# ScalarE rounds a tile's two adapters ahead of the turned scored rows, in every round

## The chip, the cores and the metric

The kernel runs on one core of a Trainium2 chip. The metric is the device time of one execution in microseconds (us). The engines are TensorE (PE in the profile; PEld is its weight load), VectorE (DVE), ScalarE (ACT), GpSimd (POOL) and SyncE (SP), which issues most of the DMAs. Each engine works off its own instructions in program order and meets the others at semaphores. Line numbers (L444) are those of the kernel before.

## The reference, cut to what matters

The input x has 64 samples of 64 rows and 1024 columns. Two layers are added to it, one after the other. Each mixes a sample's rows by a matrix of its own (layer 0) or its columns by a weight of its own (layer 1), and then applies a low-rank mixture of eight experts.

```python
# layer 0
y = einsum('bct,bcd->bdt', x, L0_cond_weights[itok_B_0_15])
result = einsum('bnd,od->bno', y, W_base) + b_base
probs = softmax(einsum('bnd,ed->bne', y, W_gate)); top 2 of 8, renormalised -> route_w
h = einsum('bnd,erd->bner', y, A0)
x = x + result + einsum('bner,eor->bno', h * route_w[..., None], B0) * SCALING
# layer 1
z = einsum('bsi,boi->bso', x, L1_cond_weight[itok_B_3_7])
scores = 8 * softmax(einsum('bsd,hd->bsh', z, Wr) + br)
low = einsum('bsd,hrd->bshr', z, A1)
x = x + 2.0 * einsum('bshr,hor,bsh->bso', low, B1, scores)
```

## The kernel before

Two samples of 64 rows make a tile of 128 rows; there are 32 tiles, and four of them lie in a ring in SBUF. Numbers that go through TensorE are held as two parts, a rounded high part and the remainder that the rounding left, so that a product is three matmuls: high by remainder, remainder by high, high by high (`product`, L271 to L275).

Before the tiles, TensorE folds layer 1's per-sample weight with the low-rank matrix and the router, for every expert in use, into `folded`. What a sample needs of it, 1024 by 136 numbers, is its *adapter*. A tile has two samples and so two adapters; they are written into one tile `adapter`, high part and remainder:

- ScalarE rounds the two adapters (`adapter_high`, L440 to L446, each a copy of 128 x 1088 numbers whose source is chosen by a register, so an address instruction stands ahead of it). It first waits for the previous tile's low product (`low_done`), which read the same buffer.
- POOL waits for both copies with one short add (`wait_col`, L764) and then subtracts, adapter by adapter, to get the remainders (`adapter_low`, L768).
- TensorE waits for both remainders and for the turned rows of the tile (`x1T`) and makes the *low product* (`make_low`, L328 to L335), in two banks, `low_ps` and `turn_ps`.

The engines run through rounds. Round r does layer 0 of tile r, layer 1 of tile r - 1 and the last adds of tile r - 2. In one round TensorE goes through: the output product of tile r - 2 (`make_out`, `out_ps`); half of the next tile's mixed rows (`turn_ps`, L286); the first group of the main products; the other half of the mixed rows; part of the second group; the turning of layer 0's result (L320); the rest of the second group; the low product of tile r - 1; the turning of layer 0's routed rows (L369); the third group; the turning of the *scored rows* `lw` (L375); and the last three products of layer 0 (`delta`). Round 32 has only layer 1 of the last tile: turning, low product, scoring, the turning of the scored rows; behind it stands the last output product.

In a round VectorE makes the remainders of what ScalarE rounded, sums the low product's parts (L629, L632), forms the scores (L641 to L659) with an exponential by ScalarE between (L462), makes the remainder of the scored rows (`lwT_low`, L671), and adds layer 0's result to the ring (`add_base`, L679). ScalarE in a round: the mixed rows' high parts (L434), the turned rows' (L453), the exponential of the routing (L457), the copies of the next mixing matrices (L426), the routed rows' (L469), the exponential of the scores (L462), the turned scored rows (`lwT_high`, L475) and the two adapters of tile r (L444). The order is written out by hand in the function `iteration` of each engine. The rounds 2 to 29 stand in a loop of four rounds, seven times; rounds 0, 1, 30, 31 and 32 are written out.

In the profile's rows a tile's name stands without its buffer number: `lwT_hi` is the rounded turned scored rows, `lwT_lo` their remainder, `adapter` the adapters' two parts, `exp` the exponentials of the scores, `neg_max` the negated maximum that the exponential takes.

Of the kernel before, what the change touches and what calls it, by code (L numbers as in the profile page):

```python
# [50 lines left out]
def build(nc, x, cond_ids, adapter_ids, w_cond, w0, bias, b0, w1, ag1, b1, br, out):  # L51
    with ExitStack() as ctx:  # L52
# [356 lines left out]
        def _(act):  # L409
# [6 lines left out]
            def cond_nos(q, r):  # L416
                return [act.value_load(ids[0:1, bass.ds(8 * q + 2 * r + b, 1)], min_val=0, max_val=CONDS - 1)
                        for b in range(2)]

            def cond(q, r, nos):  # L420

                if r >= 1 or not isinstance(q, int):
                    act.wait_ge(yT_done, 8 * q + 2 * r)
                for b, no in enumerate(nos):
                    half = slice(b * CH, (b + 1) * CH)
                    act.copy(wc[half, half], cond_table[half, bass.ds(no, 1), :].rearrange("p a n -> p (a n)")  # L426
                             ).then_inc(wc_done, 1)

            def yT_high(q, r):
                if r >= 2 or not isinstance(q, int):  # L430
                    act.wait_ge(main_done, 12 * q + 3 * (r - 2) + 3)
                for b in range(2):
                    act.wait_ge(yT_done, 8 * q + 2 * r + b + 1)
                    act.copy(yT[r % 2][:, 0, b * 512:(b + 1) * 512], turn_ps[b][:, :]).then_inc(yT_hi_done, 1)  # L434

            def adapter_nos(q, r):
                return [act.value_load(ids[0:1, bass.ds(SAMPLES + 8 * q + 2 * r + b, 1)],
                                       min_val=0, max_val=EXPERTS - 1) for b in range(2)]

            def adapter_high(q, r, nos):  # L440
                if r >= 1 or not isinstance(q, int):
                    act.wait_ge(low_done, 8 * q + 2 * r)
                for b, e in enumerate(nos):
                    act.copy(adapter[:, :, b, 0, :],  # L444
                             folded[:, bass.ds(e, 1), :, :].rearrange("p a k n -> p (a k) n")
                             ).then_inc(adapter_hi_done, 1)  # L446

            def x1T_high(q, r):
                if r >= 1 or not isinstance(q, int):
                    act.wait_ge(low_done, 8 * q + 2 * r)  # L450
                for b in range(2):
                    act.wait_ge(x1T_done, 8 * q + 2 * r + b + 1)
                    act.copy(x1T_part(b, 0), turned(b)).then_inc(x1T_hi_done, 1)  # L453

            def top_exps(q, r):
                act.wait_ge(route_step, ROUTE_STEPS * (4 * q + r) + 3)
                act.activation(top_exp[:, :], top8[:, 0:2], ACT.Exp, bias=neg_max0[:, 0:1],  # L457
                               accum_out=top_sum[:, :]).then_inc(top_exp_done, 1)

            def score_exps(q, r):  # L460
                act.wait_ge(score_step, SCORE_STEPS * (4 * q + r) + 3)
                act.activation(exp1[:, :], logits1[:, :], ACT.Exp, bias=neg_max1[:, 0:1],  # L462
                               accum_out=sum1[:, :]).then_inc(exp1_done, 1)

            def hwT_high(q, r):
                act.wait_ge(hwT_done, 4 * q + r + 1)
                if r >= 1 or not isinstance(q, int):
                    act.wait_ge(main_done, 12 * q + 3 * r)
                act.copy(hwT_hi[:, :], out_ps[0][:, 0:P]).then_inc(hwT_hi_done, 1)  # L469

            def lwT_high(q, r):
                act.wait_ge(lwT_done, 4 * q + r + 1)
                if r >= 1 or not isinstance(q, int):
                    act.wait_ge(out_done, 8 * q + 2 * r)
                act.copy(lwT_hi[:, :], low_ps[:, 0:P]).then_inc(lwT_hi_done, 1)  # L475

            def iteration(q, r, l0=True, l1=True, ahead=True, ahead2=True, loaded=None):
                if loaded:
                    nos, adapters = loaded
                if ahead2 and not loaded:  # L480
                    nos = cond_nos(q, r + 2)
                if l0 and not loaded:
                    adapters = adapter_nos(q, r)
                if ahead:
                    yT_high(q, r + 1)
                if l1:
                    x1T_high(q, r - 1)
                if l0:
                    top_exps(q, r)
                if ahead2:  # L490
                    cond(q, r + 2, nos)
                if l0:
                    hwT_high(q, r)
                if l1:
                    score_exps(q, r - 1)
                if l1:
                    lwT_high(q, r - 1)
                if l0:
                    adapter_high(q, r, adapters)

            act.wait_ge(small_landed, 64)
            act.wait_ge(const_set, 6)
# [10 lines left out]
            loaded = cond_nos(0, 2), adapter_nos(0, 0)  # L513
            act.wait_ge(unit_copied, KC * in_use + BANKS)
            iteration(0, 0, l1=False, loaded=loaded)
            iteration(0, 1)
            with act.Fori(0, (TILES - 4) // 4) as q:
                for r in range(2, 6):
                    iteration(q, r)
# [307 lines left out]
```

## Time and profile before

| | |
|---|---|
| median of 3 runs | 766.86 us (766.81 to 767.2) |
| profiled execution, its own time | 765.97 us |
| its span, first to last instruction | 763.8 us |
| granted TensorE clock, mean over the span | 0.989 |
| TensorE busy | 737.2 us (97%) |
| VectorE busy | 396.9 us (52%) |
| POOL busy | 251.0 us (33%) |
| ScalarE busy | 202.9 us (27%) |

The span is shorter than the execution's own time by what lies around the first and the last instruction. Busy shares are means over the span: the fold at its start (to about 92 us), the rounds, and the end have different limits, so the waits and the timeline have to be read for each of them. Idle time of an engine other than the one that sets the pace costs nothing by itself.

### The profile page before, as it was taken

The page shows a single profiled execution, that of the slowest core. Times are in us where ns is not written, and L with a number is a line of the kernel's source. Part 1 is how long each engine was busy: PE and PEld are TensorE (multiplying, and loading weights), DVE is VectorE, ACT ScalarE, POOL GpSimd, SP SyncE. Part 2 cuts the span into 40 slices and gives each one's busy share as a digit, 9 for nine tenths or more (in the row PEclk, how much of TensorE's full clock was granted, in tenths as well). Part 3 has the DMA queues.
Part 4 walks back from the last instruction along what each step waited for, and adds up shares of the span by engine and source line. Part 5 has one row for each costly group of instructions (what it writes and reads, how often), then busy time and mean ns, then how long its engine had stood idle before and what let it go on. Part 6 is the DMA issues. An engine that isn't in the chain of part 4 may idle for free.

```text
span 763.8 us, 14260 instructions
## 1 busy us (share of the span) xinstructions
PE 737.2 (97%) x4768; PEld 719.1 (94%) x4768; DVE 396.9 (52%) x1198; ACT 202.9 (27%) x490; POOL 251.0 (33%) x150
## 2 busy tenths in 40 slices
PE   2999999999999999999999999999999999999993
PEld 2999999999999999999999999999999999999992
DVE  2442035665556555555556665555555555566653
ACT  1111123332222232222323322222322223233220
POOL 1111043333333333333333333333333333333332
PEclk9999999999999999999999999999999999999995
DMA  9999400101111111111101111111111111011001
GB/s 330 358 397 361 151 1 30 55 32 53 56 55 55 55 55 55 55 55 55 55 31 51 35 47 55 55 55 55 55 55 55 55 55 55 34 49 44 13 28 55
DMA packets 16677, 62.16 MB, mean 81 GB/s; under 512 B 2068, under 2 KB 2068, under 8 KB 16660
## 3 DMA queue, kind: packets, MB, share of 16 engines
q1 hardware_dynamic: 15122, 55.09, 19.5%
q0 software_dynamic: 1232, 6.33, 2.3%
q10 hardware_dynamic: 306, 0.53, 0.3%
q8 instruction: 9, 0.15, 0.1%
q14 instruction: 8, 0.07, 0.0%
HBM read 45.16 MB, written 16.78 MB: 81 GB/s over the span
## 4 chain that ended last, share of the span: by engine, by line
PE 96%; DMA 1%; POOLq 1%; ACT 0%; DVE 0%; ACTq 0%; issue 0%; POOL 0%; DVEq 0%
PE main_ps L273 20%; PE main_ps L274 20%; PE main_ps L275 20%; PE main_ps L391 10%; PE turn_ps L286 8%; PE low_ps L332 4%; PE turn_ps L332 4%; PE turn_ps L320 4%; PE out_ps L273 2%; PE out_ps L274 2%; PE out_ps L275 2%; DMA ids<-in_cond_ids 1%; POOLq L52 1%; PE low_ps L375 1%; PE out_ps L369 0%
## 5 line engine op out<-in xcount | busy, mean ns | idle before, releaser
L273 PE MATMUL main_ps<-w_lo,yT 128*128 128x386 f32 (+1 forms) x768 | 271.3, 353 | 0.0
L274 PE MATMUL main_ps<-w_hi,yT 128*128 128x386 f32 (+1 forms) x768 | 260.4, 339 | 0.0
L275 PE MATMUL main_ps<-w_hi,yT 128*128 128x386 f32 (+1 forms) x768 | 260.2, 339 | 0.0
L768 POOL TENSOR_TENSOR adapter<-folded,adapter 128x1088 fp32r<-128x1088 f32 x64 | 160.5, 2529 | 18.6 <-issue 18.6
L273 PEld LDWEIGHTS main_ps<-w_lo,yT 128*128 128x128 f32 x768 | 145.2, 189 | 0.1
L274 PEld LDWEIGHTS main_ps<-w_hi,yT 128*128 128x128 f32 x768 | 145.2, 189 | 0.0
L275 PEld LDWEIGHTS main_ps<-w_hi,yT 128*128 128x128 f32 x768 | 144.5, 188 | 0.0
L764 POOL TENSOR_TENSOR wait_col<-zero_cols 128x1 f32<-128x1 f32 x32 | 6.2, 193 | 367.9 <-ACT adapter L444 367.9
L585 DVE COPY hg<-main_ps 128x136 f32<-128x136 f32 x32 | 9.6, 299 | 168.7 <-PE main_ps L275 168.7
L757 POOL TENSOR_TENSOR ring<-ring,bias_rows 128x1024 f32<-128x1024 f32 x32 | 76.3, 2384 | 52.3 <-PE turn_ps L286 46.0
L434 ACT CAST yT<-turn_ps 128x512 fp32r<-128x512 f32 x64 | 37.5, 586 | 190.8 <-PE turn_ps L286 188.6
L286 PEld LDWEIGHTS turn_ps<-wc,ring 128*128 128x128 f32 x512 | 67.8, 195 | 17.2 <-issue 14.0
L286 PE MATMUL turn_ps<-wc,ring 128*128 128x128 f32 x512 | 68.9, 279 | 14.4 <-ACT wc L426 14.0
L391 PE MATMUL main_ps<-ag_raw,stage 128*128 128x136 f32 x640 | 74.3, 279 | 0.0
L391 PEld LDWEIGHTS main_ps<-ag_raw,stage 128*128 128x128 f32 x640 | 74.2, 190 | 0.0
L444 ACT CAST adapter<-folded 128x1088 fp32r x64 | 67.5, 1105 | 0.1
L573 DVE TENSOR_TENSOR x1T<-turn_ps,x1T 128x512 fp32r<-128x512 f32 x64 | 41.2, 685 | 46.7 <-ACT x1T L453 46.7
L567 DVE TENSOR_TENSOR yT<-turn_ps,yT 128x512 fp32r<-128x512 f32 x64 | 43.9, 686 | 30.4 <-ACT yT L434 30.4
L453 ACT CAST x1T<-turn_ps 128x512 fp32r<-128x512 f32 x64 | 34.5, 591 | 54.7 <-PE turn_ps L320 54.7
L679 DVE TENSOR_TENSOR ring<-ring,main_ps 128x250 f32<-128x250 f32 (+2 forms) x96 | 46.7, 507 | 4.1 <-PE main_ps L275 4.1
L581 DVE TENSOR_TENSOR ring<-ring,out_ps 128x512 f32<-128x512 f32 x64 | 44.0, 687 | 7.1 <-PE out_ps L275 2.3
L332 PE MATMUL low_ps<-adapter,x1T 128*128 128x272 f32 x256 | 38.2, 292 | 4.4 <-POOL adapter L768 4.4
(93 smaller groups left out, 775.3 us busy)
## 6 DMA issues: line engine op xcount, KB each, us to landing
stage<-in_w SPq DMA_DIRECT2D x40, 512.0 KB, 6.4
ring<-in_x SPq DMA_DIRECT2D x32, 512.0 KB, 3.3
out<-ring SPq DMA_DIRECT2D x32, 512.0 KB, 2.6
y<-in_w POOLq DMA_DIRECT2D x5, 464.0 KB, 6.3
bias_rows<-in_w POOLq DMA_DIRECT2D x5, 464.0 KB, 6.5
ag_raw<-in_ag SPq DMA_DIRECT2D x1, 544.0 KB, 5.0
cond_table<-in_w_cond ACTq DMA_DIRECT2D x2, 256.0 KB
y<-in_b POOLq DMA_DIRECT2D x1, 512.0 KB, 6.7
```

What stands on the lines that cost most here:

```text
L273: pe.matmul(dst, st_hi, mv_lo, start=start, stop=False, skip_group_check=True)
L274: pe.matmul(dst, st_lo, mv_hi, start=False, stop=False, skip_group_check=True)
L275: return pe.matmul(dst, st_hi, mv_hi, start=False, stop=stop, skip_group_check=True)
L286: mm = pe.matmul(turn_ps[batch][:, (c % 4) * P:(c % 4 + 1) * P], ring[:, r % RING, c * P:(c + 1) * P], wc[:, :], start=True, stop=True, sk ...
L332: mm = pe.matmul(bank[:, 0:2 * HG], x1T[:, k, b, :, :].rearrange("p h n -> p (h n)"), adapter[:, k, b, :, :].rearrange("p h n -> p (h n)") ...
L391: mm = pe.matmul(main_ps[c % BANKS][:, 0:HG], stage[:, c, oc * P:(oc + 1) * P], ag1_raw[:, oc, :], start=(oc == 0), stop=(oc == KC - 1))
L444: act.copy(adapter[:, :, b, 0, :], folded[:, bass.ds(e, 1), :, :].rearrange("p a k n -> p (a k) n")).then_inc(adapter_hi_done, 1)
L567: dve.tensor_tensor(yT[r % 2][:, 1, cols], turn_ps[b][:, :], yT[r % 2][:, 0, cols], ALU.subtract).then_inc(yT_lo_done, 1)
L581: dve.tensor_tensor(row, row, out_ps[b][:, :], ALU.add).then_inc(final_done, 1)
L679: dve.tensor_tensor(row, row, main_ps[g][:, a0 - a:b - a], ALU.add).then_inc(x1_done, 1)
L757: pool.tensor_tensor(row, row, bias_rows[:, :], ALU.add).then_inc(xb_done, 1)
L768: pool.tensor_tensor(adapter[:, :, b, 1, :], folded[:, bass.ds(e, 1), :, :].rearrange("p a k n -> p (a k) n"), adapter[:, :, b, 0, :], ALU ...
```

## The change

In ScalarE's `iteration`, the call that rounds the adapters of tile r is put ahead of the call that rounds the turned scored rows of tile r - 1. Nothing else is altered, and no other engine's instructions are.

```diff
                 if l1:
                     score_exps(q, r - 1)
+                if l0:
+                    adapter_high(q, r, adapters)
                 if l1:
                     lwT_high(q, r - 1)
-                if l0:
-                    adapter_high(q, r, adapters)
```

Round 0 has no layer 1 and keeps its order, and round 32 has no adapters; so the order changes in rounds 1 to 31. ScalarE's instructions in a round of the loop, from the exponential of the scores (L462) on, with the rows that go and come marked:

```order
 L462 ACTIVATE exp,sum<-logits,neg_max 128x8
-L475 CAST lwT_hi<-low_ps 128x128
-L444 ISA
-L444 COPY adapter<-folded 128x8x136
-L444 ISA
-L444 COPY adapter<-folded 128x8x136
+L444 ISA
+L444 COPY adapter<-folded 128x8x136
+L444 ISA
+L444 COPY adapter<-folded 128x8x136
+L475 CAST lwT_hi<-low_ps 128x128
```

The copy of the scored rows (L475), which waits for TensorE, now stands behind the two casts (L444) and their address instructions (ISA) instead of ahead of them.

The last rounds, 31 and 32, on ScalarE, from the routing's exponential (L457) of round 31 to the end; before:

```order
L457 ACTIVATE top_exp,top_sum<-top,neg_max 128x2
L469 CAST hwT_hi<-out_ps 128x128
L462 ACTIVATE exp,sum<-logits,neg_max 128x8
L475 CAST lwT_hi<-low_ps 128x128
L444 ISA
L444 COPY adapter<-folded 128x8x136
L444 ISA
L444 COPY adapter<-folded 128x8x136
L453 CAST x1T<-turn_ps 128x8x64 x2
L462 ACTIVATE exp,sum<-logits,neg_max 128x8
```

and now:

```order
L457 ACTIVATE top_exp,top_sum<-top,neg_max 128x2
L469 CAST hwT_hi<-out_ps 128x128
L462 ACTIVATE exp,sum<-logits,neg_max 128x8
L444 ISA
L444 COPY adapter<-folded 128x8x136
L444 ISA
L444 COPY adapter<-folded 128x8x136
L475 CAST lwT_hi<-low_ps 128x128
L453 CAST x1T<-turn_ps 128x8x64 x2
L462 ACTIVATE exp,sum<-logits,neg_max 128x8
```

The last tile's adapters stand ahead of tile 30's scored rows; the turned rows (L453) and the exponential of round 32 keep their places behind both.

## Rows read from the trace of the kernel before

**Rows 1.** The page's part 1: busy time (share of the span) and instructions by engine.

```profile
PE 737.2 (97%) x4768; PEld 719.1 (94%) x4768; DVE 396.9 (52%) x1198; ACT 202.9 (27%) x490; POOL 251.0 (33%) x150
```

**Rows 2.** Waits of TensorE's matmuls: line waited for, us, times, longest.

```profile
...
PE low_ps L332 <- POOL adapter L768: 4.4, 1, 4.4
PE low_ps L375 <- DVE lw L659: 3.2, 1, 3.2
PE out_ps L273 <- DVE lwT_lo L671: 0.7, 1, 0.7
...
```

**Rows 3.** Timeline, middle round: start, duration (us), engine, line, operation [idle before].

```profile
329.24 0.30 ACT L462 ACTIVATE exp<-logits,neg_max 128x8 f32<-128x8 f32 x1 [1.76 <-DVE neg_max L645]
...
329.45 0.18 ACT L462 ACTIVATION_READ_ACCUMULATOR exp<-logits,neg_max 128x1 f32 x1
...
331.58 0.27 ACT L475 CAST lwT_hi<-low_ps 128x128 fp32r<-128x128 f32 x1 [1.94 <-PE low_ps L375]
...
331.74 2.11 ACT L444 CAST adapter<-folded 128x1088 fp32r x2
331.87 0.29 DVE L671 TENSOR_TENSOR lwT_lo<-low_ps,lwT_hi 128x128 fp32r<-128x128 f32 x1 [1.40 <-ACT lwT_hi L475]
...
332.61 0.19 PEld L273 LDWEIGHTS out_ps<-b_lo,lwT_hi 128*128 128x128 f32 x1
...
334.75 5.01 POOL L768 TENSOR_TENSOR adapter<-folded,adapter 128x1088 fp32r<-128x1088 f32 x2 [0.56 <-issue]
```

**Rows 4.** Timeline of the last tile's round and the low product behind it.

```profile
738.48 0.19 ACT L462 ACTIVATION_READ_ACCUMULATOR exp<-logits,neg_max 128x1 f32 x1
...
740.75 2.11 ACT L444 CAST adapter<-folded 128x1088 fp32r x2
...
741.09 1.48 DVE L679 TENSOR_TENSOR ring<-ring,main_ps 128x250 f32<-128x250 f32 x3
...
743.22 1.03 PE L320 MATMUL turn_ps<-identity,ring 128*128 128x128 f32 x8
743.66 4.92 POOL L768 TENSOR_TENSOR adapter<-folded,adapter 128x1088 fp32r<-128x1088 f32 x2 [0.47 <-issue]
...
744.52 1.29 DVE L573 TENSOR_TENSOR x1T<-turn_ps,x1T 128x512 fp32r<-128x512 f32 x2 [0.42 <-ACT x1T L453]
...
748.69 2.15 PE L332 MATMUL low_ps<-adapter,x1T 128*128 128x272 f32 x8 [4.44 <-POOL adapter L768]
```

**Rows 5.** Timeline, middle round: the low product and the negated maximum.

```profile
324.91 1.16 PE L332 MATMUL low_ps<-adapter,x1T 128*128 128x272 f32 x8
...
325.91 1.16 PE L332 MATMUL turn_ps<-adapter,x1T 128*128 128x272 f32 x8
...
329.05 0.15 DVE L645 TENSOR_SCALAR neg_max<-max 128x1 f32<-128x1 f32 x1
```

**Rows 6.** Windows: stretch, us, busy (x) per engine, granted clock, DMA share, GB/s.

```profile
747.40:747.50 0.10, 0.00 (x0) 0.00 (x0) 0.00 (x0) 0.00 (x0) 0.10 (x1) 1.00 0.00 0
...
747.60:747.70 0.10, 0.00 (x0) 0.00 (x0) 0.00 (x0) 0.00 (x0) 0.10 (x1) 0.50 0.00 0
```

**Rows 7.** Timeline of the end, behind the last tile's low product.

```profile
754.37 0.15 DVE L645 TENSOR_SCALAR neg_max<-max 128x1 f32<-128x1 f32 x1
...
755.85 0.47 PE L375 MATMUL low_ps<-identity,lw 128*128 128x128 f32 x1 [3.19 <-DVE lw L659]
...
757.00 0.79 PE L273 MATMUL out_ps<-b_lo,lwT_hi 128*128 128x512 f32 x1 [0.68 <-DVE lwT_lo L671]
...
759.97 0.69 DVE L581 TENSOR_TENSOR ring<-ring,out_ps 128x512 f32<-128x512 f32 x1 [0.59 <-PE out_ps L275]
```

**Rows 8.** Timeline, middle round: the first output matmul and the last adds.

```profile
332.78 0.40 PE L273 MATMUL out_ps<-b_lo,lwT_hi 128*128 128x512 f32 x1
...
333.68 1.39 DVE L581 TENSOR_TENSOR ring<-ring,out_ps 128x512 f32<-128x512 f32 x2
```

**Rows 9.** Timeline, middle round: the turned rows' remainders.

```profile
322.61 1.29 DVE L573 TENSOR_TENSOR x1T<-turn_ps,x1T 128x512 fp32r<-128x512 f32 x2 [1.44 <-ACT x1T L453]
```

## The prediction

> **What bounds the kernel now.** I read the share of busy time first, then TensorE's waits, then one round in the middle as a timeline, then the last round, and at the end the granted clock. TensorE is busy 97% of the span, ScalarE 27% [rows 1]: an order on ScalarE can only matter where TensorE waits for something that ScalarE started. So the list of what TensorE waits for decides. Apart from two waits before the first tile's round it has three, once each: 4.4 us for POOL's adapter remainders, 3.2 us for the scored rows, 0.7 us for the scored rows' remainder [rows 2]. All three lie after 744 us, in the round after the last tile, where the next tile's products that cover everything else are missing [rows 4, 7]. Between the first tile and there TensorE has no wait at all. The change can thus lose in each of the 31 rounds whose order it alters, and gain in the last of them alone.
>
> **The body of the loop.** In a middle round the exponential starts at 329.24 and its accumulator read ends at 329.63 (329.45 + 0.18); ScalarE then idles till 331.58, when TensorE has turned the scored rows. It rounds them, and the two adapter casts follow from 331.74, 2.11 us for the pair. They begin 0.11 us before the copy ahead of them ends (331.58 + 0.27 = 331.85) [rows 3], so an instruction in line starts about a tenth of a microsecond before the last one's end, and the address instruction ahead of each cast costs nothing visible.
>
> What is removed or added: nothing. What moves: two casts and their two address instructions, ahead of one copy. Their wait, for the previous tile's low product, is already met, as the exponential itself needs that product's sums. No DMA and no instruction of another queue moves.
>
> What it costs: the casts fit into that idle stretch. They can start at 329.63 - 0.11 = 329.52 and end at 331.63; the rounding of the scored rows, next in line, can start at 331.52, with the overlap, or at 331.63 without; it started at 331.58. The delay is 0 to 0.05 us. If the pair were slower beside VectorE's scoring chain (the trace has it only beside VectorE's adds), TensorE's slack covers it: the remainder of the scored rows ends at 331.87 + 0.29 = 332.16, and TensorE loads the weights that need it at 332.61 [rows 3]. So 0.45 us of delay is free in each round; only beyond that does each 0.1 us cost 31 x 0.1 = 3.1 us. I take 0. Below nothing is excluded here: TensorE has no wait in the body that could shrink. POOL's subtraction, 334.75 to 339.76 now, moves 2.2 us earlier; its result is wanted in the next round, and there no TensorE wait for it exists even today [rows 2, 3]: hidden.
>
> **The last round.** Here the adapters are wanted at once. The chain today: casts from 740.75, POOL's subtraction from 743.66 (2.91 us after the casts' start) for 4.92 us to 748.58, TensorE's low product at 748.69, 0.11 us later, after 4.44 us without work [rows 4]. With the change:
> - The exponential's accumulator read ends at 738.48 + 0.19 = 738.67 [rows 4]; with the 0.11 us of overlap the casts start at 738.56 instead of 740.75.
> - POOL's subtraction starts 2.91 us later, at 741.47. The pair took 4.92 us here, with TensorE idle for most of it, and 5.01 us in the middle round, with TensorE busy [rows 3, 4]. It will now lie mostly beside work, so I take 5.01: it ends at 746.48 and the low product starts at 746.59.
> - What is late next? The other operand, the remainder of the turned rows, ends at 744.52 + 1.29 = 745.81 [rows 4], 0.67 us before the adapters. They still decide, and the whole gain counts.
>
> The low product starts 748.69 - 746.59 = 2.10 us earlier. Bounds of this part alone: 2.19 us if the subtraction keeps its 4.92 us; 748.69 - 745.92 = 2.77 us at the very most, where the turned rows take over; 0 if POOL started no earlier.
>
> **The clock.** The granted clock of TensorE is 1.00 (2.4 GHz) until 747.5 and 0.50 (1.2 GHz) from 747.6 on, and stays there [rows 6]. It fell about 3.3 us after the engine's last work, the transposes that end at 743.22 + 1.03 = 744.25 [rows 4]. So today the low product and all after it run at the low level: from its start to the end of the negated maximum takes 754.37 + 0.15 - 748.69 = 5.83 us, where the middle round takes 329.05 + 0.15 - 324.91 = 4.29 us [rows 5, 7]. With the change the engine idles from 744.25 to 746.59, 2.34 us, and works again 0.9 us before the moment at which the clock fell. No row shows what an idle stretch of 2.34 us does; the only fall has 3.3 us of it, and the only bounds I have are "as before" (0) and "as in the middle round" (5.83 - 4.29 = 1.54 us). I take the second: the idle stretch is nearly a third shorter than the one that ended in a fall. Then the low product ends at 746.59 + 2.16 = 748.75 (325.91 + 1.16 - 324.91 = 2.16) [rows 5]. The next work, the turning of the scored rows, comes as today 755.85 - 754.52 = 1.33 us after the negated maximum [rows 7], at 746.59 + 4.29 + 1.33 = 752.21. That is 3.46 us of idleness, slightly more than 3.3, so I take the clock to fall there, and the last products to run at the low level as now.
>
> **Sum.** 0 (body) + 2.10 (earlier start) + 1.54 (clock) = 3.64 us. Against the profiled execution's own time, 765.97 us (span 763.8 and 2.17 around it), that is 762.33. The median of the runs shown, 766.86, stands 0.89 above the profiled one; taken off the median: **763.2 us**.
>
> **Rivals.**
> - *The clock falls all the same, before the low product or within it.* For it: the one fall that is seen, and an idle stretch that still exceeds 2 us. Against it: work resumes before that moment. Only the earlier start is left: 766.86 - 2.10 = 764.8; a fall midway gives up to half a microsecond less than that. The Trainium skill (TensorE: Matmul & The Clock Gate, section Part 1: The HAM clock gate) says that the monitor behind the clock runs freely and is not started by the kernel's work; by that rule the fall could come sooner or later against the work than in this one trace, towards this case as well as the next. No row here shows two falls to test it.
> - *The clock stays at 2.4 GHz to the end.* The second idle stretch is only 0.16 us longer than the 3.3 us of the one fall. From the first output matmul to the end of the last add takes 759.97 + 0.69 - 757.00 = 3.66 us now and 333.68 + 1.39 - 332.78 = 2.29 us in the middle round [rows 7, 8]: 1.37 us more, in all 5.01: 761.8.
> - *The change does not do what it says where it counts.* POOL starts no earlier, or some other input of the low product is late: 766.9. Against it: POOL's start hangs on the casts alone in every row, and the turned rows are ready 0.67 us sooner.
> - *Slower: POOL and VectorE block each other.* The subtraction now begins at 741.47, among VectorE's three base adds (741.09 to 742.57), which it did not touch before. If it held VectorE until it ends at 746.48, the two adds left, some 1.07 us, would end at 747.55; the transposes, 743.22 before, would start there, and 745.81 - 743.22 = 2.59 us later the turned rows' remainder is ready, at 750.14; the low product starts at 750.3, 1.6 us later than now: 768.5. It decides from the point where the wait of VectorE exceeds the slack of the transposes plus the 2.1 us won. Against it: the pair of remainders at 744.52 runs beside the subtraction that began at 743.66 and takes 1.29 us [rows 4], the same 1.29 us as the pair at 322.61 far from any subtraction [rows 9]; in the body the same overlap would find VectorE's idle time. The Trainium skill (SBUF — State Buffer, section SBUF: two separate sides) says that GpSimd and VectorE share a port pair under an exclusive lock, which VectorE needs in a 2-port mode or with two inputs in SBUF; by that rule the blocking would come only if these adds asked for it, and they, like the remainders, have one input in PSUM. The trace agrees, with 1.29 us in both places.
>
> **How the numbers follow.** Chances: forecast (763.2) 0.42; clock low all the same (764.8) 0.24; clock high to the end (761.8) 0.20; no gain (766.9) 0.08; slower (768.5, or rounding of the scored rows late by more than 0.45 us in each round) 0.06. About 0.2%, 1.5 us, is what a measurement of this kernel can tell from no change, so 765.3 is the edge of "faster". The first three are faster, save a small part of the second that lies near that edge: 0.84. The same: 0.10. Slower: 0.06. The range reaches over the first three, with half a microsecond beyond at either end for the subtraction's length: 761.3 to 765.2.
>
> **What would show it.** In the changed profile: in a middle round the casts directly behind the exponential's read, the rounding of the scored rows within 0.1 us of where it was against TensorE's turning, and still no wait of TensorE in the body. In the last round, casts some 2.2 us earlier, TensorE's wait for POOL 2.3 us instead of 4.4, and the clock at 1.00 through the low product, whose two banks take 2.2 us instead of 4.0; then a fall in the wait behind it, and output matmuls at 0.63 us each. The forecast is wrong if the low product still takes 4 us (then 764.8), if the output matmuls take 0.40 us (then 761.8), or if waits for the scored rows' remainder appear in round after round.

## The result, and the profile after

| | before | changed |
|---|---|---|
| median (lowest to highest), 6 runs each | 767.03 us (766.65 to 767.89) | 763.58 us (763.28 to 763.92) |
| profiled execution, its own time | 765.97 us | 763.28 us |
| its span | 763.8 us | 761.1 us |
| granted clock, mean over the span | 0.989 | 0.991 |

The ratio of the changed kernel's runs to those of before is 0.9956, with a 95% interval of 0.9946 to 0.9967. The changed kernel is 3.45 us faster by the medians; 3.64 were forecast, to 763.2.

The waits of TensorE in the changed kernel (line waited for, us, times, longest) answer to [rows 2]:

```profile
PE low_ps L375 <- DVE lw L659: 3.2, 1, 3.2
PE low_ps L332 <- POOL adapter L768: 2.3, 1, 2.3
PE out_ps L273 <- DVE lwT_lo L671: 0.7, 1, 0.7
```

The list has the same entries. The wait for POOL fell from 4.4 to 2.3 us, and no wait came up in the rounds.

A round in the middle, as [rows 3] (start and duration in us):

```profile
329.57 0.30 ACT L462 ACTIVATE exp<-logits,neg_max 128x8 f32<-128x8 f32 x1 [1.75 <-DVE neg_max L645]
329.78 0.19 ACT L462 ACTIVATION_READ_ACCUMULATOR exp<-logits,neg_max 128x1 f32 x1
329.87 2.08 ACT L444 CAST adapter<-folded 128x1088 fp32r x2
...
330.53 0.29 DVE L659 TENSOR_TENSOR lw<-lg,score 128x128 f32<-128x128 f32 x1
...
331.92 0.27 ACT L475 CAST lwT_hi<-low_ps 128x128 fp32r<-128x128 f32 x1
...
332.21 0.29 DVE L671 TENSOR_TENSOR lwT_lo<-low_ps,lwT_hi 128x128 fp32r<-128x128 f32 x1 [1.39 <-ACT lwT_hi L475]
...
332.85 5.04 POOL L768 TENSOR_TENSOR adapter<-folded,adapter 128x1088 fp32r<-128x1088 f32 x2 [0.55 <-issue]
...
332.95 0.19 PEld L273 LDWEIGHTS out_ps<-b_lo,lwT_hi 128*128 128x128 f32 x1
```

The whole round stands 0.33 us later than before (329.57 against 329.24), from the start of the program. Within it, the rounding of the scored rows comes 2.35 us after the exponential, where it came 2.34 after; the weight load that needs its remainder still finds it 0.45 us old (332.21 + 0.29 = 332.50 against 332.95). The casts fill what was idle time of ScalarE.

The last tile's round and the low product, as [rows 4]:

```profile
738.83 0.19 ACT L462 ACTIVATION_READ_ACCUMULATOR exp<-logits,neg_max 128x1 f32 x1
738.92 2.09 ACT L444 CAST adapter<-folded 128x1088 fp32r x2
...
741.44 1.48 DVE L679 TENSOR_TENSOR ring<-ring,main_ps 128x250 f32<-128x250 f32 x3
...
741.82 4.99 POOL L768 TENSOR_TENSOR adapter<-folded,adapter 128x1088 fp32r<-128x1088 f32 x2 [0.47 <-issue]
...
743.56 1.04 PE L320 MATMUL turn_ps<-identity,ring 128*128 128x128 f32 x8
...
744.87 1.29 DVE L573 TENSOR_TENSOR x1T<-turn_ps,x1T 128x512 fp32r<-128x512 f32 x2 [0.42 <-ACT x1T L453]
...
746.91 1.24 PE L332 MATMUL low_ps<-adapter,x1T 128*128 128x272 f32 x8 [2.31 <-POOL adapter L768]
...
747.99 1.97 PE L332 MATMUL turn_ps<-adapter,x1T 128*128 128x272 f32 x8
```

The transposes start 0.34 us later than before, the low product 1.78 us earlier: against the round's own work it comes 2.12 us earlier. VectorE's three base adds take 1.48 us beside the subtraction, as before without it. The first bank of the low product runs at full pace (1.24 us), the second does not (1.97). The granted clock tells why (stretch, us, busy of TensorE's matmuls and weight loads, VectorE, ScalarE and POOL, clock, DMA share, GB/s; compare [rows 6]):

```profile
747.50:748.00 0.50, 0.50 (x7) 0.50 (x6) 0.00 (x0) 0.00 (x0) 0.00 (x0) 1.00 0.00 0
748.00:748.50 0.50, 0.50 (x5) 0.50 (x4) 0.31 (x1) 0.00 (x0) 0.00 (x0) 0.53 0.00 0
```

A mean of 0.53 over the second stretch is 0.03 us at 1.00 and the rest at 0.50. In this execution the clock thus fell at about 748.03 us, in the middle of the low product and 1.1 us after TensorE had taken up work again. The end then answers to [rows 7]:

```profile
751.67 0.15 DVE L645 TENSOR_SCALAR neg_max<-max 128x1 f32<-128x1 f32 x1
...
754.31 0.79 PE L273 MATMUL out_ps<-b_lo,lwT_hi 128*128 128x512 f32 x1 [0.68 <-DVE lwT_lo L671]
...
757.27 0.69 DVE L581 TENSOR_TENSOR ring<-ring,out_ps 128x512 f32<-128x512 f32 x1 [0.59 <-PE out_ps L275]
```

From the low product's start to the end of the negated maximum it takes 751.67 + 0.15 - 746.91 = 4.91 us, against 5.83 before and 4.29 in the middle round; the output product and its adds take 3.65 us, as before (3.66).

### The profile page after: what moved, and what is told of

The parts are those of the page before. It is cut to its first block, busy times and chain, and to the rows that moved or that the text cites. A ratio compares the mean times of both kernels' runs of the same rounds, so it can differ in the third digit from the quotient of the medians.

```text
span 761.1 us, 14260 instructions
## 1 busy us (share of the span) xinstructions
PE 736.4 (97%) x4768; PEld 718.3 (94%) x4768; DVE 396.9 (52%) x1198; ACT 200.6 (26%) x490; POOL 251.5 (33%) x150
## 4 chain that ended last, share of the span: by engine, by line
PE 95%; DVE 1%; DMA 1%; POOLq 1%; ACT 1%; issue 0%; ACTq 0%; POOL 0%; DVEq 0%
PE main_ps L273 20%; PE main_ps L274 19%; PE main_ps L275 19%; PE main_ps L391 10%; PE turn_ps L286 8%; PE turn_ps L332 4%; PE low_ps L332 4%; PE turn_ps L320 4%; PE out_ps L273 2%; PE out_ps L274 2%; PE out_ps L275 2%; DMA ids<-in_cond_ids 1%; POOLq L52 1%; PE low_ps L375 0%; PE out_ps L369 0%
## 5 line engine op out<-in xcount | busy, mean ns | idle before, releaser
L444 ACT CAST adapter<-folded 128x1088 fp32r x64 | 66.8, 1091 | 0.0
L453 ACT CAST x1T<-turn_ps 128x512 fp32r<-128x512 f32 x64 | 34.5, 591 | 58.9 <-PE turn_ps L320 58.9
```

The lines of the kernel that those rows point to most:

```text
L444: act.copy(adapter[:, :, b, 0, :], folded[:, bass.ds(e, 1), :, :].rearrange("p a k n -> p (a k) n")).then_inc(adapter_hi_done, 1)
```

## The experiments

The theory after the result: the rounds of the body neither win nor lose; the last tile's adapters come 2.1 us earlier; and the clock gives the rest, as far as it stays high through the low product. The main rivals: a little is won in every round; the start alone counts and the clock is worth nothing; POOL and VectorE get in each other's way. In the diffs below the function and its surroundings are those of the changed kernel or of the one before, as said; line numbers in the profiles of the experiments are shifted by a few lines.

### Which rounds: the last one alone, and the others alone

The kernel before, with the new order in one round only:

```diff
+                first = isinstance(q, int) and r == TILES - 1
+                if l0 and first:
+                    adapter_high(q, r, adapters)
                 if l1:
                     lwT_high(q, r - 1)
-                if l0:
+                if l0 and not first:
                     adapter_high(q, r, adapters)
```

> The new order of ScalarE in round 31 alone; rounds 1 to 30 as before. Theory (the whole gain comes from the last tile's adapters, which TensorE waits for): as the changed kernel, 3.4 us faster than before, about 763.6 us, the low product of the last tile starting some 2.1 us earlier. Rival (the casts' earlier place saves a little in every round, about 3.4 / 31 = 0.11 us each): within 0.2 us of before, about 766.9.

Measured: 763.57 us against 766.80 for the kernel before, ratio 0.9957 (0.9943 to 0.9971). The second kernel has the condition turned round (`not (...)`), the new order in rounds 1 to 30.

> The new order in rounds 1 to 30 alone; round 31 as before. Theory: no change, 767.0 us within 0.5, TensorE's wait for POOL at the end 4.4 us as before, and no new wait in the rounds. Rival (gain in the body): some 763.7 us. Rival (a small loss in the body, hidden in the changed kernel by a larger gain at the end): above 767.5.

Measured: 766.85 against 766.80 us, ratio 1.0001 (0.9992 to 1.0010). TensorE's waits in its profile:

```profile
PE low_ps L332 <- POOL adapter L771: 4.4, 1, 4.4
PE low_ps L375 <- DVE lw L662: 3.2, 1, 3.2
PE out_ps L273 <- DVE lwT_lo L674: 0.7, 1, 0.7
```

The wait of 4.4 us is back. One of 31 rounds has the whole effect, and the other thirty nothing that can be measured.

### What the clock is worth: TensorE kept at work in its waits

Into the kernel before, and into the changed one, go matmuls whose result nothing reads:

```diff
+            def keep_busy(count):
+                for _ in range(count):
+                    pe.matmul(main_ps[0][:, 0:386], w0_hi3[:, 0, 0:P], w0_hi3[:, 0, 0:386], start=True, stop=True,
+                              skip_group_check=True)
...
                     turn_x1(q, r - 1)
+                    if not l0:
+                        keep_busy(24)
...
                     make_low(q, r - 1)
+                    if not l0:
+                        keep_busy(17)
```

In the changed kernel the first number is 12.

> The kernel before, with matmuls put into TensorE's waits of round 32 that nothing reads (24 behind the transposes, 17 behind the low product, of 386 columns into a bank no longer used): the adapters come no earlier, but TensorE is not idle. Theory (the clock is a term of its own): the low product starts at the same time, its two banks take 2.2 us instead of 4.0, 1.54 us to the negated maximum, and the last products save about 1.4 more if the clock stays at 1.00 to the end: 764.0 us. Rival (only the earlier start counts, and the slow matmuls are hidden by VectorE's sums): 767.0.

Measured: 763.94 us, ratio to before 0.9965 (0.9951 to 0.9978); 2.86 us won by the clock alone, with 3.0 expected. The low product in its profile starts no earlier against the round's work (5.58 us behind the start of the transposes, 5.47 before), but both banks run at full pace:

```profile
749.14 1.25 PE L332 MATMUL low_ps<-adapter,x1T 128*128 128x272 f32 x8 [0.31 <-issue]
...
750.23 1.17 PE L332 MATMUL turn_ps<-adapter,x1T 128*128 128x272 f32 x8
```

> The changed kernel with 12 and 17 such matmuls in the same two waits. Theory: the clock stays at 1.00 to the end; the part of the low product that ran at the low level in the profile (4.91 us to the negated maximum against 4.29) and the last products (3.66 us against 2.29) are won: 763.6 - 0.6 - 1.4 = 761.6 us. If the clock of the runs without a profile already falls behind the low product: 762.2. Rival (the clock is worth nothing): 763.6; or above it, if these matmuls hold up the low product.

Measured: 761.69 us, ratio to before 0.9932 (0.9918 to 0.9946), 1.9 us below the changed kernel. The two runs take the change apart. With the clock high to the end in both, the earlier adapters are worth 763.94 - 761.69 = 2.25 us (2.10 forecast). The change won 3.45 us against the runs of before beside it (767.03), and the new order in round 31 alone won 3.23 in this set (763.57 against 766.80); that leaves 1.0 to 1.2 us for the clock (1.54 forecast). Single runs of the two kernels lie from 763.60 to 764.31 and from 760.90 to 762.34 us, so this division is good to about half a microsecond.

### How much delay a round takes

The changed kernel with one more copy by ScalarE, ahead of the scored rows' rounding in rounds 1 to 31:

```diff
                 if l0:
                     adapter_high(q, r, adapters)
+                if l0 and l1:
+                    act.copy(y32[:, 0:256], bias_rows[:, 0:256])
                 if l1:
                     lwT_high(q, r - 1)
```

> The changed kernel with one more ScalarE copy, 256 columns from a loaded tile to an unused one, between the casts and the scored rows' rounding in rounds 1 to 31. A copy of 128 columns takes 0.27 us and of 512 columns 0.59, so some 0.37 for this: the rounding comes about 0.2 us late. Theory (0.45 us of delay is free in each round): no change, 763.6 us, and no new wait of TensorE. Rival (no slack): 31 x 0.2 = 6 us more, 769.8.

Measured: 763.63 us, as the changed kernel without it. A round of its profile:

```profile
330.61 0.30 ACT L462 ACTIVATE exp<-logits,neg_max 128x8 f32<-128x8 f32 x1 [1.75 <-DVE neg_max L647]
...
333.21 0.25 ACT L475 CAST lwT_hi<-low_ps 128x128 fp32r<-128x128 f32 x1
```

The rounding started 2.60 us behind the exponential instead of 2.35: 0.25 us late, at no cost. With 1024 columns:

> The same with 1024 columns, about 1.05 us: the rounding comes about 0.9 us late. Theory: TensorE waits some 0.45 us for the scored rows' remainder in each of the 31 rounds: 14 us more, 777.5 us. Rival (no slack): 28 us more, 791. Rival (more slack than the timeline shows): no change.

Measured: 776.91 us, 13.3 us above the changed kernel, with 14 expected. TensorE's matmuls and weight loads now wait in every round:

```profile
PEld out_ps L273 <- DVE lwT_lo L673: 16.3, 32, 1.0
PE out_ps L273 <- DVE lwT_lo L673: 6.0, 32, 0.7
```

One of the 32 is the wait of 1.0 us at the end that was there before; the other 31 are (16.3 - 1.0) / 31 = 0.49 us each. The rounding came 3.24 us behind the exponential in a round of this profile (338.19 against 334.95), 0.89 late; less the wait of 0.49 that leaves about 0.4 us of room in a round, near the 0.45 read from the timeline.

### Earlier still, and what is late next

In round 31 alone both casts go ahead of the exponential of the scores too. The forecast had named the turned rows' remainder as the next to be late.

```diff
+                last = isinstance(q, int) and r == TILES - 1
+                if l0 and last:
+                    adapter_high(q, r, adapters)
                 if l1:
                     score_exps(q, r - 1)
-                if l0:
+                if l0 and not last:
                     adapter_high(q, r, adapters)
```

> The changed kernel, and in round 31 alone the two casts stand ahead of the exponential of the scores too, directly behind the routed rows' copy. Theory (once the adapters come early enough the turned rows' remainder decides): the casts start some 2.1 us earlier, POOL ends well before the turned rows' remainder is ready at 746.16 in the changed kernel's profile, the low product starts 0.11 us behind that, 0.64 us earlier than now, and the exponential some 0.2 us late, which its slack takes: 763.6 - 0.64 = 762.9 us, and up to a microsecond less where the shorter idle stretch keeps the clock at 1.00 for more of the low product. Rival (the adapters decide to the end): some 2.1 us faster than the changed kernel, 761.5. Rival (the later exponential makes the scored rows late): slower than the changed kernel.

Measured: 764.21 us (763.4 to 765.38), ratio to before 0.9970 (0.9960 to 0.9981): not faster than the changed kernel but some 0.6 slower by the medians, though the two intervals overlap. With the matmuls that nothing reads (8 and 17) as well:

> As the run before, with 8 and 17 matmuls that nothing reads in the two waits of round 32. Theory: the same 0.64 us off the kernel that had 12 and 17 of them (761.7 us), 761.0 us, with the clock at 1.00 to the end. Rival (the adapters decide to the end): 759.6.

Measured: 762.79 us, where 761.0 was expected, and 1.1 above the run with 12 and 17. Both missed in the same way. The profile of the first shows the place, POOL's subtraction and VectorE's product of scores and low rows in round 31:

```profile
740.70 5.04 POOL L771 TENSOR_TENSOR adapter<-folded,adapter 128x1088 fp32r<-128x1088 f32 x2 [0.47 <-issue]
740.74 2.62 DVE L662 TENSOR_TENSOR lw<-lg,score 128x128 f32<-128x128 f32 x1
...
743.41 0.33 PE L375 MATMUL low_ps<-identity,lw 128*128 128x128 f32 x1 [1.57 <-DVE lw L662]
```

POOL began 0.04 us ahead of the product, and the product, 0.29 us in every other round, took 2.62: it ended 0.15 us after the first of POOL's two subtractions, which took 2.50 us. TensorE stood for 1.57 us. The casts were early enough (the low product then waited for the turned rows' remainder, 1.7 us), but what they set off ran into VectorE. This is the mechanism of the prediction's slower rival, at another instruction.

Four runs ask whether the order of the two decides. In the first, one cast stays ahead of the exponential and the other goes behind it, so that POOL starts after the product:

```diff
+                last = isinstance(q, int) and r == TILES - 1
+                if l0 and last:
+                    adapter_high(q, r, adapters, (0,))
                 if l1:
                     score_exps(q, r - 1)
                 if l0:
-                    adapter_high(q, r, adapters)
+                    adapter_high(q, r, adapters, (1,) if last else (0, 1))
```

> The changed kernel, and in round 31 alone one of the two casts stands ahead of the exponential of the scores and the other behind it. In the run with both ahead, VectorE's product lw of 128 columns took 2.62 us instead of 0.29 and ended with POOL's first subtraction, which had begun 0.04 us before it. Theory (whichever of the two starts first holds the other off): with the split, POOL begins some 1.2 us behind the start of lw, lw takes 0.29 us, and the turned rows' remainder decides the low product, 0.64 us earlier than in the changed kernel: 762.9 us or up to a microsecond less by the clock. Rival (an earlier subtraction always costs VectorE): 764 to 765, lw at 2.6 us. Rival (the adapters still decide): 762.5.

Measured: 762.89 us, ratio to before 0.9944 (0.9931 to 0.9958). In round 31 and behind it:

```profile
740.91 0.29 DVE L663 TENSOR_TENSOR lw<-lg,score 128x128 f32<-128x128 f32 x1
...
742.16 5.01 POOL L772 TENSOR_TENSOR adapter<-folded,adapter 128x1088 fp32r<-128x1088 f32 x2 [0.47 <-issue]
...
747.64 1.24 PE L332 MATMUL low_ps<-adapter,x1T 128*128 128x272 f32 x8 [1.71 <-DVE x1T L577]
```

The product is at 0.29 us again, and the low product now waits for the turned rows' remainder, as said. The gain over the changed kernel is 0.7 us by the medians (0.64 expected); the two intervals overlap, so the wait's new releaser shows it better than the time does.

With the matmuls that nothing reads (8 and 17) as well:

> The same split with 8 and 17 matmuls that nothing reads in the two waits of round 32. Theory: 0.64 us below the changed kernel with 12 and 17 of them (761.7): 761.0 us. Rival (an earlier subtraction always costs VectorE): 762.8 as with both casts ahead.

Measured: 761.21 us, ratio to before 0.9931 (0.9917 to 0.9944): the lowest median of the study, not to be told from the 761.69 of the run without the split, by their intervals.

The other test leaves both casts ahead and makes POOL later, by more work for POOL:

```diff
                 pool.tensor_tensor(wait_col[:, :], zero_cols[:, :], zero_cols[:, :], ALU.add)
+                if isinstance(q, int) and r == TILES - 1:
+                    for n in range(4):
+                        pool.tensor_tensor(y32[:, n:n + 1], zero_cols[:, :], zero_cols[:, :], ALU.add)
```

> As the run with both casts of round 31 ahead of the exponential, and POOL does four adds of one column more before its subtractions there, so that it begins 0.4 to 0.8 us later. Theory: lw starts first and takes 0.29 us, POOL's subtractions are still done before the turned rows' remainder: 762.9 us or a little less, over 1 us faster than without the four adds (764.2) although POOL does more. Rival (lw is slow as the casts are early, whatever POOL does): 764.2 or more.

Measured: 762.43 us, ratio to before 0.9944 (0.9930 to 0.9957), 1.8 us faster than the same kernel without the four adds, and clear of its interval. The adds took 0.63 us, but POOL had been idle for 0.47 us there, so its subtraction began only 0.15 us later against the casts (3.06 us behind their start instead of 2.91), not the 0.4 to 0.8 expected. It was enough: this time VectorE began first, by 0.07 us:

```profile
741.49 0.29 DVE L662 TENSOR_TENSOR lw<-lg,score 128x128 f32<-128x128 f32 x1
741.56 5.11 POOL L774 TENSOR_TENSOR adapter<-folded,adapter 128x1088 fp32r<-128x1088 f32 x2
```

Last, both casts ahead of the exponential in every round:

```diff
+                if l0:
+                    adapter_high(q, r, adapters)
                 if l1:
                     score_exps(q, r - 1)
-                if l0:
-                    adapter_high(q, r, adapters)
```

> Both casts ahead of the exponential of the scores in all rounds 1 to 31. By the middle round's timeline POOL would begin its subtractions some 2.9 us behind the casts' start, within 0.1 us of the start of lw. Theory (the one that starts first holds the other off): where POOL wins, lw takes 2.6 us and TensorE waits about 1.6 us in the round; in all 31 rounds 50 us more, 813 us; where lw wins, nothing, 763; so anything between by how many rounds it loses. Rival (the 2.62 us were peculiar to the last round): 763 to 764.

Measured: 767.62 us, ratio to before 1.0013 (1.0004 to 1.0022), all of the gain given back. A middle round of it, and the last:

```profile
334.41 0.29 DVE L659 TENSOR_TENSOR lw<-lg,score 128x128 f32<-128x128 f32 x1
334.45 5.14 POOL L768 TENSOR_TENSOR adapter<-folded,adapter 128x1088 fp32r<-128x1088 f32 x2 [0.55 <-issue]
...
745.12 5.04 POOL L768 TENSOR_TENSOR adapter<-folded,adapter 128x1088 fp32r<-128x1088 f32 x2 [0.47 <-issue]
745.15 2.62 DVE L659 TENSOR_TENSOR lw<-lg,score 128x128 f32<-128x128 f32 x1
```

and TensorE's waits for the product:

```profile
PE low_ps L375 <- DVE lw L659: 8.3, 4, 3.5
```

Of the four waits one, 3.5 us, is that of the end; three rounds lost the race and cost (8.3 - 3.5) / 3 = 1.6 us each, 4.8 us in all. That is most of the 5.2 us by which the median stands above the 762.43 of the run before, which loses none. In the middle round VectorE won by 0.04 us; in the last it lost by 0.03. Which rounds lost is no chance in this profile: they are rounds 1, 30 and 31, the three of the 31 that are written out, and VectorE won all 28 rounds of the loop. POOL is idle for 0.55 us ahead of its subtraction in the loop's round above and for 0.47 in the last, and those 0.08 us are more than the margin. In the loop the addresses of POOL's subtraction hang on the loop's counter; that the 0.08 us go there is not shown.

## Why the prediction was right, and where it missed

- *TensorE's waits decide, and only the last round can gain.* Right: one round alone gives 763.57, the other thirty 766.85 against 766.80.
- *The casts fit into ScalarE's idle time, with 0.45 us to spare in each round.* Right: the rounding came 0.01 us later; an added delay of 0.25 us cost nothing, and one beyond the room cost 0.49 us per round in the waits.
- *The low product starts 2.10 us earlier.* Right: 2.12 us against the round's own work in the profile, 2.25 us by the two runs with the clock held high. The subtraction took 4.99 us (5.01 taken).
- *The turned rows are late next, 0.67 us sooner than the adapters.* Right: with the adapters earlier still, TensorE waits for them.
- *The clock: 1.54 us, since the engine resumes before the moment of the fall, and a fall in the second wait.* This step missed in its reason, and in part in its size. The forecast took the 3.3 us between TensorE's last work and the fall for a property of the idle stretch, and from that it had the clock at 1.00 through a low product of 2.2 us. In the changed profile the clock fell within the low product, which took 3.05 us (747.99 + 1.97 - 746.91). The falls in the profiles do not hang on the length of the idle stretch: in the run with rounds 1 to 30 alone TensorE stood for 4.43 us and the clock was at 1.00 to the end of them, and in the changed kernel it stood for 2.31 us and the clock fell in the work behind them. The rows (the two stretches around the fall in the run with round 31 alone, then in the run without it, with its low product):

```profile
748.50:749.00 0.50, 0.50 (x6) 0.50 (x5) 0.16 (x1) 0.00 (x0) 0.00 (x0) 1.00 0.00 0
749.00:749.50 0.50, 0.50 (x5) 0.50 (x4) 0.47 (x2) 0.00 (x0) 0.00 (x0) 0.59 0.00 0
```

```profile
750.00:750.50 0.50, 0.04 (x1) 0.07 (x1) 0.00 (x0) 0.00 (x0) 0.35 (x1) 1.00 0.00 0
750.50:751.00 0.50, 0.50 (x3) 0.50 (x4) 0.00 (x0) 0.00 (x0) 0.00 (x0) 0.72 0.00 0
```

```profile
750.46 1.93 PE L332 MATMUL low_ps<-adapter,x1T 128*128 128x272 f32 x8 [4.43 <-POOL adapter L771]
```

| profile | clock rises at the start | low product starts | clock falls | from that start to the negated maximum |
|---|---|---|---|---|
| before | 17.1 | 748.69 | 747.55 | 5.83 us |
| rounds 1 to 30 alone | 20.3 | 750.46 | 750.72 | 5.60 us |
| changed | 17.6 | 746.91 | 748.03 | 4.91 us |
| round 31 alone | 18.6 | 747.58 | 749.09 | 4.56 us |
| changed, with the copy of 256 columns | 20.0 | 747.94 | 753.9 | 4.37 us |

The fall came 1.1 us ahead of the low product before, and 0.3, 1.1, 1.5 and 6 us behind its start in the others, three times while TensorE was at work on it. In the run of the table's last row it came neither there nor in the wait for the scored rows, where it was forecast. That wait lasted 3.44 us and ended at 753.64 with the clock still at 1.00; the clock fell 0.2 us later, while TensorE turned the scored rows:

```profile
752.40:754.00 1.60, 0.33 (x1) 0.14 (x1) 0.69 (x3) 0.34 (x2) 0.00 (x0) 0.96 0.00 0
```

There the whole low product ran at the high level, and the term has nearly its full size (5.83 - 4.37 = 1.46 us). By the medians it was worth 1.0 to 1.2 us. What the forecast called a rival, a fall within the low product, is what the profiled execution did. The half microsecond at most that the rival gave to this case was too little: the term was 0.92 us in the changed profile and 1.27 in that with round 31 alone. The Trainium skill (TensorE: Matmul & The Clock Gate, section Part 1: The HAM clock gate) says that the monitor behind the clock runs freely and not from the kernel's start; the table agrees, as the moment of the fall shifts by several microseconds against the same work from one execution to the next.
- *POOL and VectorE do not block each other.* Right for the instructions named: the base adds take 1.48 us beside the subtraction, and the changed kernel's product of scores and low rows ends 2.0 us before the subtraction begins (330.82 against 332.85). The forecast did not look at this product, which the casts' move brought 2 us nearer to the subtraction; in the runs that brought it another 2 us nearer, each lost round cost 1.6 us. The Trainium skill (SBUF — State Buffer, section SBUF: two separate sides) says that a GpSimd instruction that reads SBUF and a VectorE instruction with two inputs in SBUF exclude each other for the whole of the one that starts first; `lg` and `score` are both in SBUF, and the trace agrees with 2.62 us against 0.29. For the adds, with one input in PSUM, it agrees with 1.48 in both kernels.

The sum came out at 3.45 us for 3.64 because its larger term was sized from rows and its smaller one, right in sign, was cut by a fall whose moment varies. That the smaller one came so near is in part luck, as the reason given for it did not hold. The two profiled executions bear the terms out: their spans differ by 2.7 us, which is 2.12 for the earlier adapters and 0.92 for the clock, less the 0.34 us by which the last round of the changed kernel's execution lay later from the start of the program.

The moment of the fall goes with what the clock did at the start. At the start of the program TensorE's matmuls come 0.21 to 0.23 us apart up to the moments that the table gives for the rise, and 0.12 us apart from there on. The same stretch of the fold, before and in the run with rounds 1 to 30 alone (the matmuls in it are the first number in brackets):

```profile
18.00:19.00 1.00, 1.00 (x11) 1.00 (x10) 0.84 (x2) 0.37 (x3) 0.00 (x0) 1.00 1.00 401
```

```profile
18.00:19.00 1.00, 1.00 (x6) 1.00 (x6) 0.17 (x1) 0.58 (x1) 0.00 (x0) 1.00 1.02 410
```

The column of the clock reads 1.00 in both, as these traces have no record of the clock ahead of its rise; so the pace has to be read. The fall lies 730.4 to 730.5 us behind the rise in the first four profiles and 733.9 in the last, wherever TensorE's wait stood. A late rise also costs time at the start: where the clock rose 3.1 us after the first matmul (before), the first matmul behind the fold started 78.1 us after it, and where it rose 5.9 us after (rounds 1 to 30 alone), 79.4. So single executions of one kernel can differ by a microsecond through their clock alone, and the clock's term has to be read from medians. What sets the moment of the rise stays open.

## What to carry to other kernels

When an engine's order is changed in all rounds, ask which rounds have a waiting consumer: here 30 of 31 had none, and the last, where nothing is left to hide behind, had all of the gain. Where a wait gets shorter, look at what the earlier work sets off on a third engine, instruction by instruction with its operands, and how little time separates the two in the new timeline, in written-out rounds as well as in the loop's. At the end of a kernel, price the work behind a wait at both levels of the clock.

## What the runs showed of the hardware

A race between POOL and VectorE was decided by hundredths of a microsecond: with VectorE 0.04 us ahead its product took 0.29 us and POOL's pair 5.14, with POOL 0.01 to 0.04 ahead the product took 2.60 to 2.64 and the pair 5.04 or 5.05. The loser waits for one instruction of the other, not for both: the product came in between POOL's two subtractions. And more work on an engine made the kernel faster: four adds by POOL took 1.8 us off the run with both casts ahead, and 41 matmuls that nothing reads took 2.9 us off the kernel before. The clock can fall while TensorE is at work: it did so 0.3, 1.1 and 1.5 us after work had been taken up again, behind waits of 4.43, 2.31 and 2.30 us.
